# Two-layer graph network on one core: in the last block the one-hots become the weights, sums are turned back, and gathers are shared out anew

## The chip, the cores and the metric

The kernel runs on one core of one Trainium2 chip. Its time is device microseconds of that core, the median of several runs.

## The reference

There are 12500 nodes with 128 features each and 400000 edges, sorted by destination. Destinations are squared uniform numbers, so low nodes have many edges. Layer 0 sums an edge network over each node's edges. Layer 1 is attention over the same edges, and this change lies in it:

```python
z_node = feats_node @ Wn.T
logits = z_src @ a_src + z_dst @ a_dst + z_edge @ a_e
e = leaky_relu(logits, 0.2)
alpha = softmax of e over the edges of one dst
h = segment_sum(alpha[:, None] * z_node[src], dst)
x = x + (layernorm(x) through relu) + h
```

## The kernel before, in words

Edges are taken in 625 groups of 640 (5 tiles of 128). The program is a chain of blocks; a block begins on every engine only when all engines have left the one before it. Layer 0's loop, the node loops (one of them is L755, another the table loop that writes `z_table`), and then these:

- The lookup block finds a score for each edge's source by one-hot products in bf16 (L1036). VectorE picks from the results.
- The softmax block computes alpha, mainly by long scans on VectorE, and ends with copies that turn alpha back into edge order (L1285).
- The dense block handles the first 200 groups, in 18 rounds: TensorE multiplies two one-hots for each of 128 nodes or pieces (L1447), then multiplies the counts with the whole table of z (L1454).
- The last block handles the other 425 groups. Each of its steps takes one group and one window of 64 destination columns. A group whose destinations span more than one window gets several steps; here 425 groups make 426 steps, in 71 turns of a hardware loop that handles RING = 6 steps. The loop reads its group and window numbers from a table into registers at the head of each turn (`steps_from`), on every engine that needs them.
- The final block adds `h` to `x` and stores it.

The 425 groups need z rows gathered by source. A gather is an indirect transfer that GpSimd issues, five for a group (`gather_group`, L953). From their buffer the rows are stored contiguously in `stage`, from where the last block's SyncE loads them again (`rows`), up to six steps ahead. GpSimd has time in the earlier blocks, so the gathers are shared out by hand: EARLY groups in the lookup block, MIDDLE in the softmax block, LATE in the dense block, the rest in the last block. GpSimd waits for the store of a buffer before it gathers into it again (GROWS = 4 buffers). Each block waits for its own stores before it closes. Behind its gathers in the last block GpSimd handles the dense block's result in 18 piece rounds (L1601, L1602, L1605), one behind the other.

In a step of the last loop VectorE builds five weighted one-hots (`weighted`, L1657: 128 edges x 64 columns, alpha where the column is the edge's destination), HALF = 3 steps ahead of their use; TensorE multiplies them:

```python
ins = pe.matmul(ps_s[u][:, 0:W], rows[:, u, j, :], hot[:, u, j, :],
                start=(j == 0), stop=(j == TILES - 1))
```

The gathered rows (128 x 128) are the weights and the one-hot (128 x 64) is what moves; the result has 128 features x 64 columns, the layout of `h_t`, and VectorE adds it there (L1676). VectorE also computes offsets (L1649) and copies alpha (L1651) for the step six ahead. ScalarE only issues the stores of the gathered groups in this block. A float32 product is two instructions in the trace.

Of the kernel before, what the change touches and what calls it, by code (L numbers as in the profile page):

```python
# [5 lines left out]
ALU = mybir.AluOpType  # L6
# [6 lines left out]
P = 128  # L13
TILES = 5
GROUP = TILES * P
W = 64
# [9 lines left out]
LOOK = 5  # L26
GROWS = 4
DENSE_STRIPS = 40
EARLY = 130
MIDDLE = 12  # L30
LATE = 170
HOTS = 32
QUAD = 4

# [1 line left out]
def bass_gnn(nc, x, src, dst, src_el, dst_el, ea16, ea64, w_emb, b_emb, w_lin, b_lin, wn, we, wa, out, x_part=125):  # L36
# [66 lines left out]
    with whole:  # L103
# [15 lines left out]
        waits_passed = sem(whole, "waits_passed")  # L119
        gath_in = [sem(whole, f"gath_in{u}") for u in range(GROWS)]  # L120
        staged = [sem(whole, f"staged{u}") for u in range(GROWS)]
        jumps_set, piece_in, piece_added = (sem(whole, n) for n in ("jumps_set", "piece_in", "piece_added"))
        dst_e = tensor(whole, "dst_e", [P, n_tiles])
        r_e = tensor(whole, "r_e", [P, n_tiles])
# [1413 lines left out]
        with ExitStack() as sums:  # L1538
            h_t = tensor(sums, "h_t", [D, n_pad])
            with ExitStack() as c:  # L1540
# [51 lines left out]
                @block.gpsimd  # L1592
                def _(pool):
                    pool.iota(cols[:, :], [[1, W]], 0, 0, allow_small_or_imprecise_dtypes=True).then_inc(const1, 1)
                    pool.memset(h_t[:, n_pad // 2:n_pad], 0.0).then_inc(zeroed, 1)
                    for n in range(GC - G0, n_groups - G0):
                        pool.wait_ge(staged[n % GROWS], 16 * (n // GROWS))
                        gather_group(pool, G0 + n, gath[:, n % GROWS], gath_in[n % GROWS])
                    batches = pool.value_load(counts[0:1, 3:4], min_val=-(-DT // P), max_val=NB)
                    with pool.Fori(0, batches) as i:  # L1600
                        pool.dma_start(piece_h[:, :], hp_tab[bass.ds(i * P, P)]).then_inc(piece_in, 16)  # L1601
                        pool.dma_start(piece_i[:, :], idx_tab[bass.ds(i * P, P)]).then_inc(piece_in, 16)  # L1602
                        pool.wait_ge(piece_in, i * 32 + 32)
                        alone(pool)
                        pool.indirect_dma_start(x1_table, bass.IndirectOffsetOnAxis(ap=piece_i[:, 0:1], axis=0), piece_h[:, :], None,  # L1605
                                                compute_op=ALU.add).then_inc(piece_added, 16)
                        pool.wait_ge(piece_added, i * 16 + 16)
                        alone(pool)

                @block.scalar  # L1610
                def _(act):
                    act.sem_inc(ready, GC)
                    for n in range(GC - G0, n_groups - G0):
                        act.wait_ge(gath_in[n % GROWS], 80 * (n // GROWS + 1))
                        act.dma_start(stage[n], gath[:, n % GROWS, :, :].rearrange("p j d -> p (j d)")
                                      ).then_inc(staged[n % GROWS], 16)
                        if n > GC - G0:
                            act.wait_ge(staged[(n - 1) % GROWS], 16 * ((n - 1) // GROWS + 1))
                            act.sem_inc(ready, 1)
                    act.wait_ge(staged[(n_groups - G0 - 1) % GROWS], 16 * ((n_groups - G0 - 1) // GROWS + 1))  # L1620
                    act.sem_inc(ready, 1)

                @block.tensor
                def _(pe):
                    n = tail_iterations(pe)
                    with pe.Fori(0, n) as i:
                        for u in range(RING):
                            s = i * RING + u
                            pe.wait_ge(rows_in[u], i * 16 + 16)
                            pe.wait_ge(hot_set, s + 1)  # L1630
                            pe.wait_ge(added, s + 1)
                            for j in range(TILES):
                                ins = pe.matmul(ps_s[u][:, 0:W], rows[:, u, j, :], hot[:, u, j, :],  # L1633
                                                start=(j == 0), stop=(j == TILES - 1))
                            ins.then_inc(summed, 1)

                @block.vector
                def _(v):
                    v.sem_inc(added, RING)
                    v.memset(h_t[:, 0:n_pad // 2], 0.0).then_inc(zeroed, 1)  # L1640
                    v.wait_ge(zeroed, 2)
                    v.wait_ge(const1, 1)
                    n = tail_iterations(v)
                    s0 = first_step(v)

                    def scalars(entry, at, u):

                        g = group_of(v, entry, G0)
# [12 lines left out]
                    at = step_at(v, s0, 0)  # L1661
                    first = steps_from(mybir.EngineType.DVE, at, RING, G0)
                    for u in range(RING):
                        scalars(first[u], at, u)
# [107 lines left out]
```

## Time and profile before

| | us |
|---|---|
| runs shown | 5154.38, 5161.78, 5162.1; median 5161.78 |
| profiled execution | 5177.2 |
| its span | 5175.5 |
| TensorE busy in the span | 3879.7 (75%) |
| VectorE busy | 3668.8 (71%) |
| GpSimd busy | 2969.4 (57%) |
| ScalarE busy | 823.8 (16%) |

A share of busy time is a mean over blocks with different limits. So the blocks are read one by one: which engine leaves a block last, and what a loop's turn consists of. PEclk, the granted clock, is the share of TensorE's full clock that was granted; its two levels are 1.2 GHz (0.50) and 2.4 GHz (1.00), and values between them are means of the two. A releaser behind "<-" names what ended an engine's idle time; "issue" is idle time in which the engine waited for nothing that the profile shows, such as the reading of registers.

### The profile page before, as it was taken

How to read it: one execution, taken by the hardware profiler on the slowest of the kernel's cores; microseconds unless marked ns; L12 is line 12 of the kernel's file. 1: busy time of each engine (PE TensorE's matmuls, PEld its weight loads, DVE VectorE, ACT ScalarE, POOL GpSimd, SP SyncE). 2: the span in 40 equal slices, each digit the busy share in tenths (PEclk: the TensorE clock that was granted, in tenths of full speed). 3: DMA queues.
4: the chain of work that ended last, by engine and by line, in shares of the span. 5: the costliest groups of instructions: out<-in, count | busy, mean ns of one | idle time of the engine just before them, and what ended most of it. 6: DMA issues, size and time to landing. Idle time of an engine off the chain costs nothing. (4 is left out here: it accounts for less than half of the span.)

```text
span 5175.5 us, 131836 instructions
## 1 busy us (share of the span) xinstructions
PE 3879.7 (75%) x30315; PEld 3436.2 (66%) x30315; DVE 3668.8 (71%) x17875; ACT 823.8 (16%) x2220; POOL 2969.4 (57%) x3061
## 2 busy tenths in 40 slices
PE   0177777777735777777608999999999788888887
PEld 0155555555624666666507998889999688888886
DVE  5466666666636999999968888888887555555555
ACT  0033333333420000000002222222222000000000
POOL 0165555555217777777487777777720777775200
PEclk9599999999766776776658888889888555555555
DMA  2244444444234777777524433434310677776546
GB/s 96 95 115 115 115 115 114 114 114 114 73 109 112 189 210 209 210 209 209 153 99 138 108 104 109 107 105 107 107 49 5 206 230 232 230 230 197 144 131 186
DMA packets 513784, 726.56 MB, mean 140 GB/s; under 512 B 100437, under 2 KB 362978, under 8 KB 512476
## 3 DMA queue, kind: packets, MB, share of 16 engines
q1 hardware_dynamic: 364524, 489.21, 30.3%
q0 software_dynamic: 74944, 141.94, 13.1%
q10 hardware_dynamic: 74182, 94.24, 5.0%
q14 instruction: 125, 1.02, 0.1%
q8 instruction: 9, 0.15, 0.0%
HBM read 553.76 MB, written 171.14 MB: 140 GB/s over the span
## 5 line engine op out<-in xcount | busy, mean ns | idle before, releaser
L953 POOL DMA_INDIRECT gath<-z_table,src_g x2125 | 2105.5, 991 | 695.8 <-issue 647.1
L1633 PE MATMUL ps_w<-hot,rows 128*128 128x64 f32 x4260 | 927.4, 422 | 190.2 <-DVE hot L1657 190.2
L1633 PEld LDWEIGHTS ps_w<-hot,rows 128*128 128x128 f32 x4260 | 914.1, 332 | 203.6 <-DVE hot L1657 203.6
L1036 PE MATMUL ps_q<-q_part,low_hot 128*128 128x98 bf16 x9375 | 724.0, 249 | 293.5 <-DVE low_hot L1068 280.9
L1036 PEld LDWEIGHTS ps_q<-q_part,low_hot 128*128 128x128 bf16 x9375 | 608.5, 121 | 409.1 <-DVE low_hot L1068 409.1
L1447 PE MATMUL ps_a<-high_hot,low_hot 128*128 128x98 f32 x4608 | 815.9, 333 | 25.0 <-DVE high_hot L1490 7.8
L1076 DVE SCALAR_TENSOR_TENSOR picked<-high_row,high_e,ps_q 128x98 bf16<-128x98 f32 x3125 | 788.2, 312 | 24.8 <-PE ps_q L1036 1.4
L1447 PEld LDWEIGHTS ps_a<-high_hot,low_hot 128*128 128x128 f32 x4608 | 717.6, 229 | 122.8 <-issue 45.3
L1490 DVE TENSOR_SCALAR high_hot<-count_row,digit_c,alpha_c 128x98 f32<-128x98 f32 x2304 | 786.2, 341 | 0.0
L576 POOL TENSOR_TENSOR product<-edge_f,v_edge 128x320 f32<-128x320 f32 x630 | 618.6, 1001 | 278.7 <-DVE r_e L689 268.7
L1489 DVE TENSOR_SCALAR low_hot<-count_row,digit_c 128x128 f32<-128x128 f32 x2304 | 655.9, 285 | 130.1 <-PE ps_a L1447 66.0
L637 PEld LDWEIGHTS ps_s<-hot,hid 128*65 128x65 f32 x6300 | 472.2, 141 | 323.2 <-ACT hid L589 204.0
L628 PE MATMUL ps_u<-w_emb_x,ea 128*128 128x320 f32 x1262 | 494.8, 474 | 208.9 <-DMA ea<-in_ea 135.6
L637 PE MATMUL ps_s<-hot,hid 128*65 128x64 f32 x6300 | 488.1, 226 | 153.7 <-ACT hid L589 150.0
L665 DVE TENSOR_TENSOR hot<-cols,offs 128x320 f32<-128x320 f32 x633 | 339.8, 537 | 298.1 <-ACT offs L595 167.1
L1657 DVE TENSOR_SCALAR hot<-cols,offs,alpha_s 128x64 f32<-128x64 f32 x2145 | 526.5, 330 | 0.0
L1676 DVE TENSOR_TENSOR h_t<-h_t,ps_w 128x64 f32 x426 | 93.9, 221 | 469.1 <-issue 384.5
L1454 PE MATMUL ps_h<-z_all,piece_a 128*128 128x128 f32 x3528 | 398.8, 276 | 0.0
L1454 PEld LDWEIGHTS ps_h<-z_all,piece_a 128*128 128x128 f32 x3528 | 398.0, 193 | 0.0
L589 ACT ACTIVATE hid<-ps_u 128x320 f32<-128x320 f32 x631 | 275.2, 436 | 690.6 <-PE ps_u L628 558.0
L1401 ACT ACTIVATE piece_a<-ps_a 128x392 f32<-128x392 f32 x576 | 283.1, 497 | 552.5 <-PE ps_a L1447 543.8
L628 PEld LDWEIGHTS ps_u<-w_emb_x,ea 128*128 128x128 f32 x1262 | 195.0, 195 | 235.9 <-issue 232.0
(299 smaller groups left out, 2495.1 us busy)
## 6 DMA issues: line engine op xcount, KB each, us to landing
rows<-stage SPq DMA_DIRECT2D x432, 320.0 KB
edge_f<-in_ea SPq DMA_DIRECT2D x636, 160.0 KB, 2.2
low_b<-lo_tab SPq DMA_DIRECT2D x625, 160.0 KB
stage<-gath ACTq DMA_DIRECT2D x243, 320.0 KB
stage<-gath SPq DMA_DIRECT2D x182, 320.0 KB
gath<-z_table,src_g POOLq DMA_INDIRECT x2125
ea<-in_ea SPq DMA_DIRECT2D x636, 40.0 KB, 1.8
xn<-in_x SPq DMA_DIRECT2D x1, 6250.0 KB
```

Of the source, the lines that this page charges most:

```text
L576: pool.tensor_tensor(product[:, u % 2, :, :], edge_f[:, u, :, :], v_all, ALU.mult).then_inc(product_set, 1)
L628: pe.matmul(ps_u[u % 2][:, 0:TILES * H], ea[:, u, :], w_emb_x[:, :], start=True, stop=True).then_inc(embedded, 1)
L637: ins = pe.matmul(ps_s[u][0:H + 1, 0:W], hid[:, u % 2, j, :], hot[:, u, j, :], start=(j == 0), stop=(j == TILES - 1))
L953: pool.indirect_dma_start(rows[:, j, :], None, z_table, bass.IndirectOffsetOnAxis(ap=src_g[:, t:t + 1], axis=0)).then_inc(rows_in, 16)
L1036: ins = pe.matmul(ps_q[u][:, j * HI:(j + 1) * HI], low_hot[:, u, j * P:(j + 1) * P], q_part[:, k, :], start=(k == 0), stop=(k == 2))
L1076: ins = v.scalar_tensor_tensor(out=picked[:, u, j, :], in0=high_row[:, :], scalar=high_e[:, bass.ds(t, 1)], in1=ps_q[u][:, j * HI:(j + 1) ...
L1447: pe.matmul(ps_a[k // QUAD % 4][:, at:at + HI], low_hot[:, k % HOTS, :], high_hot[:, k % HOTS, :], start=True, stop=True).then_inc(piece_d ...
L1454: ins = pe.matmul(ps_h[:, 0:D], piece_a[:, h, :], z_all[:, h, :], start=(h == 0), stop=(h == HI - 1))
L1489: v.tensor_scalar(low_hot[:, k % HOTS, :], count_row[:, :], digit_c[:, 0, k:k + 1], None, ALU.is_equal)
L1490: v.tensor_scalar(high_hot[:, k % HOTS, :], count_row[:, 0:HI], digit_c[:, 1, k:k + 1], alpha_c[:, k:k + 1], ALU.is_equal, ALU.mult).then_ ...
L1633: ins = pe.matmul(ps_s[u][:, 0:W], rows[:, u, j, :], hot[:, u, j, :], start=(j == 0), stop=(j == TILES - 1))
L1657: ins = v.tensor_scalar(hot[:, u, j, :], cols[:, :], offs[:, u, j:j + 1], alpha_s[:, u, j:j + 1], ALU.is_equal, ALU.mult)
```

## The change

In the last block the operands of the product trade places: the one-hots (128 x 64) are the weights and the gathered rows (128 x 128) move. The sum of a step then has 64 columns x 128 features. ScalarE copies it from its bank to `window`, TensorE turns it back by a transpose into another bank (`ps_d`), one step later than the products (at the end of a turn at once), and VectorE adds that to `h_t`. Three banks hold sums and three hold turned ones. ScalarE computes the offsets and copies alpha, so VectorE reads six table entries a turn and not twelve. GpSimd issues the stores of the block itself, two groups behind the gather, and counts a group as ready once its store has landed, four groups behind. EARLY, MIDDLE and LATE go from 130, 12, 170 to 136, 24, 205; 60 groups and not 113 are left to the last block.

```diff
-EARLY = 130
-MIDDLE = 12
-LATE = 170
+EARLY = 136
+MIDDLE = 24
+LATE = 205
...
+                offs_base = tensor(c, "offs_base", [P, n_table])
+                window = tensor(c, "window", [W, HALF, D])
-                ps_s = [bank(c, f"ps_w{i}") for i in range(RING)]
+                ps_s = [bank(c, f"ps_w{i}", 512, W) for i in range(HALF)]
+                ps_d = [bank(c, f"ps_d{i}") for i in range(HALF)]
...
                 @block.gpsimd
-                    for n in range(GC - G0, n_groups - G0):
-                        pool.wait_ge(staged[n % GROWS], 16 * (n // GROWS))
-                        gather_group(pool, G0 + n, gath[:, n % GROWS], gath_in[n % GROWS])
+                    def store_group(n):
+                        pool.wait_ge(gath_in[n % GROWS], 80 * (n // GROWS + 1))
+                        pool.dma_start(stage[n], gath[:, n % GROWS, :, :].rearrange("p j d -> p (j d)")).then_inc(stored[n % GROWS], 16)
+                    def announce(n):
+                        pool.wait_ge(stored[n % GROWS], 16 * ((n - (GC - G0)) // GROWS + 1))
+                        pool.sem_inc(ready, 1)
+                    pool.sem_inc(ready, GC)
+                    for n in range(GC - G0, n_groups - G0 + GROWS):
+                        if n >= GC - G0 + GROWS:
+                            announce(n - GROWS)
+                        if n < n_groups - G0:
+                            gather_group(pool, G0 + n, gath[:, n % GROWS], gath_in[n % GROWS])
+                        if GC - G0 + 2 <= n < n_groups - G0 + 2:
+                            store_group(n - 2)
...
                 @block.scalar
-                    act.sem_inc(ready, GC)
-                    for n in range(GC - G0, n_groups - G0):
-                        act.wait_ge(gath_in[n % GROWS], 80 * (n // GROWS + 1))
-                        act.dma_start(stage[n], ...).then_inc(staged[n % GROWS], 16)
...
+                    def scalars(entry, at, s, u):
+                        g = group_of(act, entry, G0)
+                        act.wait_ge(hot_set, s + 1)
+                        alone(act)
+                        act.activation(offs[:, u, :], dst_e[:, bass.ds(g * TILES, TILES)], ACT.Identity,
+                                       bias=offs_base[:, bass.ds(at + u, 1)]).then_inc(scalars_set, 1)
+                        act.activation(alpha_s[:, u, :], alpha_e[:, bass.ds(g * TILES, TILES)], ACT.Copy).then_inc(scalars_set, 1)
...
+                    with act.Fori(0, n) as i:
+                        at = step_at(act, s0, i + 1)
+                        steps = steps_from(mybir.EngineType.Activation, at, RING, G0)
+                        for u in range(RING):
+                            s = i * RING + u
+                            act.wait_ge(summed, s + 1)
+                            act.activation(window[:, u % HALF, :], ps_s[u % HALF][:, 0:D], ACT.Copy).then_inc(copied, 1)
+                            scalars(steps[u], at, s + RING, u)
...
                 @block.tensor
+                    def turn(s, u):
+                        pe.wait_ge(copied, s + 1)
+                        pe.wait_ge(added, s + 1)
+                        alone(pe)
+                        pe.transpose(ps_d[u % HALF][:, 0:W], window[:, u % HALF, :], ident[0:W, 0:W]).then_inc(turned, 1)
...
                             pe.wait_ge(rows_in[u], i * 16 + 16)
-                            pe.wait_ge(hot_set, s + 1)
-                            pe.wait_ge(added, s + 1)
+                            pe.wait_ge(hot_set, s + (RING + 1))
                             for j in range(TILES):
-                                ins = pe.matmul(ps_s[u][:, 0:W], rows[:, u, j, :], hot[:, u, j, :],
+                                ins = pe.matmul(ps_s[u % HALF][:, 0:D], hot[:, u, j, :], rows[:, u, j, :],
                                                 start=(j == 0), stop=(j == TILES - 1))
                             ins.then_inc(summed, 1)
+                            if u:
+                                turn(s - 1, u - 1)
+                        turn(i * RING + (RING - 1), RING - 1)
...
                 @block.vector
+                    v.tensor_scalar(offs_base[:, :], base_f[:, :], -1.0, None, ALU.mult).then_inc(const1, 1)
-                        v.tensor_tensor(offs[:, u, :], dst_e[:, bass.ds(g * TILES, TILES)],
-                                        base_f[:, bass.ds(at + u, 1)].to_broadcast([P, TILES]), ALU.subtract).then_inc(scalars_set, 1)
-                        v.tensor_copy(alpha_s[:, u, :], alpha_e[:, bass.ds(g * TILES, TILES)]).then_inc(scalars_set, 1)
...
-                        steps = steps_from(mybir.EngineType.DVE, at, 2 * RING, G0)
+                        steps = steps_from(mybir.EngineType.DVE, at, RING, G0)
...
-                            v.wait_ge(summed, s + 1)
-                            v.wait_ge(added, s + RING)
-                            v.tensor_tensor(h_t[:, bass.ds(b, W)], h_t[:, bass.ds(b, W)], ps_s[u][:, 0:W], ALU.add).then_inc(added, 1)
                             weighted(s + HALF, (u + HALF) % RING)
-                            scalars(steps[u + RING], at + RING, u)
+                            v.wait_ge(turned, s + 2)
+                            v.wait_ge(added, s + HALF)
+                            v.tensor_tensor(h_t[:, bass.ds(b, W)], h_t[:, bass.ds(b, W)], ps_d[u % HALF][:, 0:W], ALU.add).then_inc(added, 1)
```

## Rows read from the trace of the kernel before

**Rows 1.** Windows: us, busy PE PEld DVE ACT POOL, granted clock, DMA share, GB/s

```profile
230.00:1360.00 1130.00, 834.49 (x7562) 638.02 (x7562) 685.24 (x1893) 434.04 (x1373) 664.10 (x734) 0.98 0.41 114
...
1543.00:2571.00 1028.00, 724.43 (x9376) 608.69 (x9376) 951.59 (x6884) 0.00 (x0) 745.00 (x751) 0.69 0.70 191
2705.00:4021.00 1316.00, 1259.10 (x8398) 1156.80 (x8398) 1082.98 (x4942) 308.10 (x669) 837.47 (x852) 0.86 0.34 95
4040.00:5132.00 1092.00, 922.90 (x4241) 909.57 (x4240) 624.65 (x3408) 0.00 (x0) 574.56 (x609) 0.50 0.65 197
```

**Rows 2.** Timeline of VectorE in the last loop: start us, us, instruction

```profile
4040.32 0.22 DVE L1676 TENSOR_TENSOR h_t<-h_t,ps_w 128x64 f32 x1 [2.46 <-PE ps_w L1633]
...
4352.04 0.22 DVE L1676 TENSOR_TENSOR h_t<-h_t,ps_w 128x64 f32 x1 [4.36 <-issue]
4352.19 1.21 DVE L1657 TENSOR_SCALAR hot<-cols,offs,alpha_s 128x64 f32<-128x64 f32 x5
4353.32 0.16 DVE L1649 TENSOR_TENSOR offs<-dst_e,base_f 128x5 f32 x1
...
4353.46 0.21 DVE L1676 TENSOR_TENSOR h_t<-h_t,ps_w 128x64 f32 x1
...
5121.70 0.22 DVE L1676 TENSOR_TENSOR h_t<-h_t,ps_w 128x64 f32 x1 [4.37 <-issue]
```

**Rows 3.** Groups of instructions in the last loop: busy us, mean ns, idle before

```profile
L1676 DVE TENSOR_TENSOR h_t<-h_t,ps_w 128x64 f32 x425 | 93.7, 221 | 468.4 <-issue 384.5 <-PE ps_w L1633 83.9
...
L1601 POOL DMA_DIRECT2D piece_h<-hp_tab x18 | 10.2, 564 | 57.6 <-DMA x_table<-piece_h,piece_i 49.5 <-issue 8.1
```

**Rows 4.** Timeline of TensorE: table loop, dense stretch, last loop

```profile
1478.81 0.70 PE L899 MATMUL ps_h<-ident,scaled 125*128 125x125 f32 x5
...
2789.27 22.05 PE L1454 MATMUL ps_h<-z_all,piece_a 128*128 128x128 f32 x196
...
4353.46 13.06 PE L1633 MATMUL ps_w<-hot,rows 128*128 128x64 f32 x60 [1.17 <-DVE hot L1657]
```

**Rows 5.** Timeline of GpSimd at the ends of its gathers

```profile
2571.80 4.01 POOL L953 DMA_INDIRECT gath<-z_table,src_g  x1 [48.02 <-POOLq L962]
...
2705.20 0.24 POOL L1360 IOTA count_row<- 128x128 f32 x1 [5.22 <-POOLq L1093]
...
2705.91 0.95 POOL L953 DMA_INDIRECT gath<-z_table,src_g  x1 [0.38 <-issue]
...
3801.25 0.94 POOL L953 DMA_INDIRECT gath<-z_table,src_g  x1 [0.30 <-issue]
...
4732.67 0.94 POOL L953 DMA_INDIRECT gath<-z_table,src_g  x1 [0.30 <-issue]
...
4893.42 1.66 POOL L1605 DMA_INDIRECT x_table<-piece_h,piece_i  x1 [2.59 <-DMA piece_i<-idx_tab]
```

**Rows 6.** Timelines of GpSimd and VectorE in the softmax stretch

```profile
2576.11 7.28 POOL L953 DMA_INDIRECT gath<-z_table,src_g  x1 [0.30 <-issue]
...
2682.99 0.68 DVE L1285 COPY r_e<-ps_v 128x500 f32<-128x500 f32 x1 [0.67 <-PE ps_v L1191]
```

**Rows 7.** The first layer's waits and offsets, and ScalarE's copy in the dense stretch

```profile
DVE hot L665 <- issue: 131.0, 52, 2.9
...
L595 ACT ACTIVATE offs<-dst_e,minus_base x636: 282/290/301, 232.1 to 1359.5; 128x5 f32 x159
...
L1408 ACT ACTIVATE h_rows<-ps_h 128x128 f32<-128x128 f32 x18 | 5.0, 277 | 372.4 <-PE ps_h L1454 372.4
```

**Rows 8.** Windows: the loop L755, the table loop, the last loop gathering and not

```profile
1374.00:1410.00 36.00, 35.54 (x157) 33.82 (x156) 30.26 (x90) 26.09 (x79) 0.00 (x0) 0.50 0.00 0
1482.00:1486.00 4.00, 3.53 (x31) 3.19 (x30) 2.29 (x8) 2.73 (x7) 0.62 (x2) 1.00 0.36 108
4030.00:4730.00 700.00, 583.20 (x2680) 574.94 (x2680) 399.11 (x2159) 0.00 (x0) 529.49 (x560) 0.50 0.75 231
4905.00:5125.00 220.00, 189.24 (x871) 186.42 (x871) 124.57 (x691) 0.00 (x0) 0.00 (x0) 0.50 0.42 130
```

More of the change, by code:

```diff
@@ L121, in bass_gnn @@
         staged = [sem(whole, f"staged{u}") for u in range(GROWS)]
+        stored = [sem(whole, f"stored{u}") for u in range(GROWS)]
         jumps_set, piece_in, piece_added = (sem(whole, n) for n in ("jumps_set", "piece_in", "piece_added"))
@@ L1548, in bass_gnn @@
                 piece_i = tensor(c, "piece_i", [P, 1], I32)
-                ps_s = [bank(c, f"ps_w{i}") for i in range(RING)]
+                offs_base = tensor(c, "offs_base", [P, n_table])
+                window = tensor(c, "window", [W, HALF, D])
+                ps_s = [bank(c, f"ps_w{i}", 512, W) for i in range(HALF)]
+                ps_d = [bank(c, f"ps_d{i}") for i in range(HALF)]
+                copied, turned = sem(c, "copied"), sem(c, "turned1")
                 const1, zeroed, ready = sem(c, "const1"), sem(c, "zeroed1"), sem(c, "ready")
@@ L1611, in _ @@
                 def _(act):
-                    act.sem_inc(ready, GC)
-                    for n in range(GC - G0, n_groups - G0):
-                        act.wait_ge(gath_in[n % GROWS], 80 * (n // GROWS + 1))
[L1615 to L1621, printed above, removed]
+                    n = tail_iterations(act)
+                    s0 = first_step(act)
+                    def scalars(entry, at, s, u):
[5 more added lines that the diff above has]
+                        act.activation(alpha_s[:, u, :], alpha_e[:, bass.ds(g * TILES, TILES)], ACT.Copy).then_inc(scalars_set, 1)
+                    act.wait_ge(const1, 2)
+                    at = step_at(act, s0, 0)
+                    first = steps_from(mybir.EngineType.Activation, at, RING, G0)
+                    for u in range(RING):
+                        scalars(first[u], at, u, u)
+                    with act.Fori(0, n) as i:
+                        at = step_at(act, s0, i + 1)
+                        steps = steps_from(mybir.EngineType.Activation, at, RING, G0)
+                        for u in range(RING):
+                            s = i * RING + u
+                            act.wait_ge(summed, s + 1)
+                            act.activation(window[:, u % HALF, :], ps_s[u % HALF][:, 0:D], ACT.Copy).then_inc(copied, 1)
+                            scalars(steps[u], at, s + RING, u)
                 @block.tensor
@@ L1625, in _ @@
                     n = tail_iterations(pe)
+                    def turn(s, u):
[3 more added lines that the diff above has]
+                        pe.transpose(ps_d[u % HALF][:, 0:W], window[:, u % HALF, :], ident[0:W, 0:W]).then_inc(turned, 1)
+                    pe.sem_inc(turned, 1)
+                    pe.sem_inc(added, 1)
                     with pe.Fori(0, n) as i:
@@ L1629, in _ @@
                             pe.wait_ge(rows_in[u], i * 16 + 16)
-                            pe.wait_ge(hot_set, s + 1)
-                            pe.wait_ge(added, s + 1)
+                            pe.wait_ge(hot_set, s + (RING + 1))
                             for j in range(TILES):
-                                ins = pe.matmul(ps_s[u][:, 0:W], rows[:, u, j, :], hot[:, u, j, :],
+                                ins = pe.matmul(ps_s[u % HALF][:, 0:D], hot[:, u, j, :], rows[:, u, j, :],
                                                 start=(j == 0), stop=(j == TILES - 1))
                             ins.then_inc(summed, 1)
+                            if u:
+                                turn(s - 1, u - 1)
+                        turn(i * RING + (RING - 1), RING - 1)
                 @block.vector
                 def _(v):
-                    v.sem_inc(added, RING)
+                    v.sem_inc(added, HALF - 1)
+                    v.sem_inc(hot_set, RING)
+                    v.tensor_scalar(offs_base[:, :], base_f[:, :], -1.0, None, ALU.mult).then_inc(const1, 1)
                     v.memset(h_t[:, 0:n_pad // 2], 0.0).then_inc(zeroed, 1)
                     v.wait_ge(zeroed, 2)
-                    v.wait_ge(const1, 1)
+                    v.wait_ge(const1, 2)
                     n = tail_iterations(v)
                     s0 = first_step(v)
-                    def scalars(entry, at, u):
-                        g = group_of(v, entry, G0)
-                        v.tensor_tensor(offs[:, u, :], dst_e[:, bass.ds(g * TILES, TILES)],
-                                        base_f[:, bass.ds(at + u, 1)].to_broadcast([P, TILES]), ALU.subtract).then_inc(scalars_set, 1)
-                        v.tensor_copy(alpha_s[:, u, :], alpha_e[:, bass.ds(g * TILES, TILES)]).then_inc(scalars_set, 1)
                     def weighted(s, u):
@@ L1659, in weighted @@
                         ins.then_inc(hot_set, 1)
[L1661 to L1664, printed above, removed]
                     for u in range(HALF):
```

## The prediction, made before the change was run

> **What bounds the kernel now.** I read the granted clock and busy time by stage first [rows 1]. The span is 5175.5 us. The change touches four stretches: lookup (1543 to 2571), softmax (2571 to 2705), dense (2705 to 4021) and the last block's loop (4040 to 5132). That loop is 1092 us long, TensorE is busy for 923 of them, and its granted clock is 0.50 throughout, the lower of the two levels. Then I read VectorE's timeline in this loop [rows 2]. One turn of the loop handles six steps; from the first add of turn 1 (4040.32) to the first add of turn 71 (5121.70) are 70 turns, 1081.4/70 = 15.45 us each. In a turn VectorE works through six steps at 1.42 us (4352.04 to 4353.46: an add 0.15, five one-hots 1.13, offsets and alpha 0.14) and sits idle at the head of the turn (4.36 us in the turn shown), where it reads twelve table entries into registers; the mean is 384.5/70 = 5.5 us [rows 2, 3]. 6 x 1.42 + 5.5 = 14.0. TensorE runs the 60 product instructions of six steps in 13.06 us without a break, having waited 1.17 us for one-hots before the run shown and 2.4 a turn on the mean (15.45 - 13.06) [rows 4]. So neither engine alone sets 15.45: VectorE needs 14.0, TensorE 13.06, and with one-hots only three steps ahead their pauses add 1.45 us to the busier one.
>
> The third view is GpSimd's timeline at the ends of the blocks [rows 5], for the gathers that the change redistributes. The first gather of the softmax stretch is at 2571.80, after 48.0 us of idle: the lookup stretch's gathers were over at 2523.8. In the softmax stretch VectorE's last copy ends at 2683.7 [rows 6], yet the next block's first GpSimd instruction, at 2705.20, comes only 5.2 us after the last gather's end at 2700.0: this stretch is bound by its 12 gathered groups already. In the dense stretch the gathers end at 3802.2, while TensorE is busy for 1259 us of the stretch [rows 1].
>
> **The change, part by part.**
>
> *Gather shares.* A group is five gathers, each 0.94 us and 0.30 us behind the one before, some 1.25 us apart, 6.25 a group where nothing disturbs them [rows 5]. Lookup: 6 more groups at the dense stretch's dearer 6.45 (below) are 39 us behind 2523.8, so 2563, and 5.2 to close: 2568, under 2571. I take 0, bounds 0 and +3. Softmax: 12 more groups, 60 gathers. VectorE is through by then, so nothing stretches them, and nothing covers them: 60 x 1.25 = +75.0 us. Hidden they would be only if VectorE or the others ended later, and those are done at 2684. Bounds +72 and +80. Dense: 850 gathers took 2705.91 to 3802.2, 6.449 us a group; 205 groups are 1322.0 us, and 5.2 to close make 1327.3 against the stretch's present 1316, so GpSimd becomes its bound by +11.7. Bounds +8 (the 35 added groups at 6.25 and a shorter close) and +16. Together +87. Last block: 60 groups instead of 113.
>
> *Stores moved to GpSimd.* Each group's store is now issued by GpSimd's queue. The nearest row is its small load L1601, 0.56 us for 128 runs of 512 bytes [rows 3]; the stores have 128 runs of 2560 bytes. Between 0.56 and five times that a group, 60 groups take 60 x (6.25 + 0.56 to 2.8) = 409 to 543 us, and the 18 piece rounds behind them 163 us (from the last gather's end at 4733.6 to 3.5 us behind the last round's scatter at 4893.4, as a round is 9.1 long) [rows 5]: GpSimd is through by 572 to 706 us of a loop that I put at 767. Cost 0 as long as that holds; a loop under 706 us would need the smaller price. With the old 113 groups it would have been 706 + 163 = 869: without the redistribution GpSimd would bind the new loop. That is what it buys. A store queued behind gathers delays no reader: group 365 + k is ready at about 7k us and wanted at 1.8 x (365 + k).
>
> On the row: in the softmax stretch one gather took 7.28 us instead of 0.94, and the first there 4.01, while VectorE worked on its long rows [rows 5, 6]; the last gather of the last loop took 0.94. The Trainium skill, "DMA: Bandwidth & Descriptors", section "SWDGE vs HWDGE vs iDMA", speaks against this move: plain transfers belong on SyncE's and ScalarE's queues, because GpSimd has to write the descriptors and VectorE can lock it out. By it the stores could stretch in the last loop; the trace bears the lock-out out in the softmax stretch and not in this loop, and both readings leave the sum above as it is while GpSimd ends before the loop.
>
> *VectorE.* Offsets and alpha leave it: 0.14 of 1.42 us a step. One-hots (1.13) and the add (0.14 to 0.15) stay: 6 x 1.27 = 7.6 a turn. It reads six entries a turn instead of twelve. The nearest row is the first layer's loop, where VectorE reads six: 131.0 us over 52 heads = 2.5, longest 2.9 [rows 7]. Bounds 2.5 and the present 5.5; I take 2.8. VectorE's turn: 10.4.
>
> *ScalarE*, idle in this loop until now but for store issues, gets three small operations a step: the window's copy at 0.28 (L1408, a larger one) and two of 0.29 (the first layer's L595, the same 128 x 5 form) [rows 7]: 6 x 0.86 = 5.2, and six entries at the head, 2.8 as on VectorE: 8.0 a turn, under VectorE's 10.4. Behind its head stand the copy of step 0, for which TensorE's turning back waits.
>
> *TensorE.* Weights are now 64 columns, what moves is 128. At the upper clock the row is L1454, 128 x 128 on 128 x 128: 196 in 22.05 us, 112.5 ns each [rows 4]. A step is 10 of them, 1.125, and one transpose; the nearest is L899, five in 0.70, so 0.14 each [rows 4]. Six steps 7.6 us, and once a turn, behind the sixth step, it waits uncovered for ScalarE's copy: 0.28 and two hand-overs, an estimate of 0.7. 8.3 a turn. At the lower clock nothing is gained: the step's products stay at the present 2.18 (13.06/6), and with a transpose at 0.2 a turn is 13.06 + 1.2 + 0.7 = 15.0.
>
> So the change turns on the granted clock. Rows for it [rows 1, 8]: the old loop (64 columns moving onto 128 of weights) stood at 0.50 even through unbroken runs of 13.06 us. L1454 (128 onto 128) ran at the pace of the upper level. The first layer's loop stood at 0.98 over 1130 us although TensorE was busy for only 834 of them; it multiplies onto weights of 65 columns with all 128 rows (L637) between wide products (L628). The loop L755 stood at 0.50 while busy for 35.5 of 36 us, with operands of 65 rows and 125 columns of weights. In rows the new loop is like L1454 and L637 and unlike L755; in what moves it is like L1454 and unlike the old loop; in its half-wide weights it is like L637, which stood at 0.98. I take the upper level.
>
> The Trainium skill, "TensorE: Matmul & The Clock Gate", section "Part 4: PE-mode transpose", says that transposes do not count toward the busy clock; by that, one transpose a step could hold the loop at the lower level, and the sum would be that of the second rival. The table loop, which has five of L899's transposes to ten product instructions, stood at 1.00 [rows 8], against it.
>
> *Sum.* A turn: VectorE 10.4, and 0.4 for its waits on the turned-back sums (TensorE's turn is now 2.1 us shorter than VectorE's and not 0.9, so less than the present 1.45; chosen, bounds 0 and 1.45) = 10.8. Over 71 turns (15.45 - 10.8) x 71 = -330. Head of the block: ScalarE prepares the scalars during VectorE's 5.34 us memset, -4. Gather shares +87. Total -247. The profiled execution's own time is 5177.2 (span 5175.5), so 4930; it lies 15.4 above the median 5161.8, on which the same saving gives **4915**. A measurement of this kernel tells 0.2%, 10 us, from no change.
>
> **Rivals.**
> 1. *The pauses add up.* ScalarE's head pause delays the copy, TensorE waits, VectorE waits for the sum: turns of 11.8 to 14.3. For it: the old loop lost 1.45 over its busier engine. Or transfers: DMA was 0.75 busy while gathering and 0.42 with row loads alone [rows 8]; loads at 1.8 us a step instead of 2.6 raise the latter to 0.61, with gathers at their old 0.33 that is 0.94, for some 450 us. 11.8 to 14.3 us a turn give 4990 to 5160.
> 2. *The clock stays at 0.50* (the other side). Turns of 15.0: -32 and +83 (87 less the 4 at the head) is 5213, slower. Its place is the five products of a step; it decides from 15.45 - 83/71 = 14.28 us a turn on. For it: no row has 64-column weights alone. Against: L637, and nothing else that L755 shares with the new loop.
> 3. *The softmax stretch hides its 12 groups* (the change of shares is free): 75 less, 4840. Against: GpSimd is last there by 16 us [rows 5, 6].
>
> **From cases to numbers.** Forecast (turns 10.0 to 11.8) 0.62, own range 4858 to 4986. Rival 1: 0.18. Rival 2: 0.12. Rival 3: 0.04. Turns under 10.0: 0.04. The range 4840 to 5100 leaves out rival 2, the slow end of rival 1 (0.03) and part of the fastest turns, under 0.2 together. Faster: all of the forecast, of 3 and of short turns, and nearly all of rival 1: 0.86; same 0.02; slower 0.12.
>
> **What the profile after would show.** Granted clock 0.9 or more in the last loop; turns near 10.8 us from first add to first add; heads of 2.5 to 3 us on VectorE; TensorE at about 1.13 us a step and waiting for one-hots or copies; a softmax stretch near 209 us (133.9 + 75) with GpSimd last; a dense stretch near 1328 with no idle GpSimd at its end; GpSimd done before the loop is. Wrong it would be by a clock of 0.50, by heads still at 5 us, or by row loads that land late.

## The result and the profile after

The new kernel takes 4898.39 us (median of 4 runs, 4894.01 to 4900.58) against 5161.94 (4 runs, 5154.38 to 5166.08) for the kernel before on the same chip: a ratio of 0.9488, 95% interval 0.9476 to 0.9499. That is 263.6 us less; 4915 was forecast. The profiled execution took 4899.31 us, with a span of 4897.7 where before had 5175.5.

The windows by stage, for comparison with [rows 1, 8]: lookup, softmax, dense and last loop; then the last loop while groups are gathered, and while rows are only loaded. The columns are us, busy PE PEld DVE ACT POOL, granted clock, DMA share and GB/s.

```profile
1543.00:2573.00 1030.00, 726.57 (x9376) 611.11 (x9376) 951.90 (x6884) 0.00 (x0) 774.05 (x781) 0.69 0.72 194
2573.00:2781.00 208.00, 16.90 (x74) 14.05 (x74) 98.82 (x55) 6.41 (x6) 166.83 (x121) 0.52 0.25 84
2781.00:4107.00 1326.00, 1259.71 (x8398) 1159.88 (x8398) 1083.39 (x4942) 308.88 (x669) 1008.63 (x1027) 0.85 0.39 112
4127.50:4842.00 714.50, 607.29 (x4601) 506.04 (x4601) 531.17 (x2512) 271.38 (x1256) 359.06 (x403) 0.99 0.78 249
4128.00:4500.00 372.00, 314.29 (x2396) 261.86 (x2394) 275.49 (x1302) 140.70 (x651) 289.25 (x325) 1.00 0.86 286
4715.00:4840.00 125.00, 107.41 (x819) 89.61 (x820) 94.86 (x453) 48.33 (x225) 0.00 (x0) 1.00 0.64 198
```

The last loop now stands at a granted clock of 0.99, the upper of the two levels, where it stood at 0.50. The softmax stretch is the only one that grew much.

GpSimd's timeline at the ends of its gathers, as in [rows 5]: the bracket is its idle time before the instruction.

```profile
2573.70 3.99 POOL L954 DMA_INDIRECT gath<-z_table,src_g  x1 [10.88 <-POOLq L963]
...
2780.96 0.24 POOL L1361 IOTA count_row<- 128x128 f32 x1 [4.21 <-POOLq L1094]
...
4107.31 0.18 POOL L1599 IOTA cols<- 128x64 f32 x1 [4.19 <-POOLq L1292]
...
4495.44 0.59 POOL L1604 DMA_DIRECT2D stage<-gath  x1
...
4502.30 0.59 POOL L1604 DMA_DIRECT2D stage<-gath  x1
...
4537.09 1.67 POOL L1625 DMA_INDIRECT x_table<-piece_h,piece_i  x1 [3.17 <-DMA piece_i<-idx_tab]
...
4710.51 1.65 POOL L1625 DMA_INDIRECT x_table<-piece_h,piece_i  x1 [4.22 <-DMA piece_i<-idx_tab]
```

Read downwards. The softmax stretch lasts from 2573.70 to 2780.96, 207.3 us, and its end comes 4.2 us behind GpSimd's last gather, so GpSimd is last there. The dense stretch ends in the same way at 4107.31, after 1326.4 us, so GpSimd is its bound too. In the last block a group takes 6.86 us (4495.44 to 4502.30: five gathers and a store of 0.59). The piece rounds take (4710.51 - 4537.09)/17 = 10.2 us each. GpSimd is through near 4714, some 140 us before the loop's last add.

VectorE's timeline in the loop, as in [rows 2]: the first add of turn 1, a run of steps, and the first add of turn 71.

```profile
4127.52 0.22 DVE L1716 TENSOR_TENSOR h_t<-h_t,ps_d 128x64 f32 x1 [1.32 <-PE ps_d L1668]
...
4841.42 0.21 DVE L1716 TENSOR_TENSOR h_t<-h_t,ps_d 128x64 f32 x1
4841.55 1.20 DVE L1700 TENSOR_SCALAR hot<-cols,offs,alpha_s 128x64 f32<-128x64 f32 x5
4842.66 0.21 DVE L1716 TENSOR_TENSOR h_t<-h_t,ps_d 128x64 f32 x1
4845.08 1.21 DVE L1700 TENSOR_SCALAR hot<-cols,offs,alpha_s 128x64 f32<-128x64 f32 x5 [2.21 <-issue]
4846.20 0.21 DVE L1716 TENSOR_TENSOR h_t<-h_t,ps_d 128x64 f32 x1
```

Seventy turns took 718.7 us, 10.27 each, down from 15.45. A step is 1.24 (4841.42 to 4842.66). The waits in the loop show what is left (engine, line, what it waited for: us in total, times, longest; VectorE's rows from 4130 to 4840, TensorE's from 4127.5 to 4842):

```profile
DVE hot L1700 <- ACT alpha_s L1642: 82.8, 28, 3.8
DVE hot L1700 <- issue: 67.1, 30, 2.9
PE ps_d L1668 <- ACT window L1656: 60.3, 133, 1.4
DVE hot L1700 <- ACT offs L1640: 30.4, 11, 3.6
DVE h_t L1716 <- PE ps_d L1668: 2.4, 3, 1.3
```

VectorE waited 2.4 us in all for turned-back sums. The three rows of L1700 are its heads, the idle time at the start of a turn: 180.3 us over 69 of them, 2.6 a turn. Two of the rows name ScalarE, but only because ScalarE happened to write something just before; the scalars that the head's step needs were written in the turn before.

### The profile page after: what moved, and what is told of

The parts are those of the page before. It is cut to its first block and busy times, and to the rows that moved or that the text cites. A ratio compares the mean times of both kernels' runs of the same rounds, so it can differ in the third digit from the quotient of the medians.

```text
span 4897.7 us, 134923 instructions
## 1 busy us (share of the span) xinstructions
PE 3577.7 (73%) x30741; PEld 3046.3 (62%) x30741; DVE 3589.6 (73%) x17012; ACT 1103.7 (23%) x3510; POOL 3012.3 (62%) x3121
## 5 line engine op out<-in xcount | busy, mean ns | idle before, releaser
L1700 DVE TENSOR_SCALAR hot<-cols,offs,alpha_s 128x64 f32<-128x64 f32 x2145 | 523.3, 325 | 184.1 <-ACT alpha_s L1642 82.8
L1678 PE MATMUL ps_w<-rows,hot 128*64 128x128 f32 x4260 | 546.0, 278 | 79.5 <-DVE hot L1700 67.9
L1678 PEld LDWEIGHTS ps_w<-rows,hot 128*64 128x64 f32 x4260 | 460.1, 138 | 110.8 <-DVE hot L1700 89.2
L690 DVE TENSOR_REDUCE r_e<-product 128x320 f32 x630 | 303.5, 482 | 46.1 <-issue 18.7
```

What stands on the lines that cost most here:

```text
L1678: ins = pe.matmul(ps_s[u % HALF][:, 0:D], hot[:, u, j, :], rows[:, u, j, :], start=(j == 0), stop=(j == TILES - 1))
```

## Experiments

The kernel before ran beside each group of runs, with medians of 5165.8 to 5167.8 us; ratios are to these. The groups ran on different chips, so small differences between kernels of two groups are read from the ratios. A turn is worked out as above, from the first add of turn 1 to the first add of turn 71.

**The gather shares alone**, on the old kernel:

```
-EARLY = 130
-MIDDLE = 12
-LATE = 170
+EARLY = 136
+MIDDLE = 24
+LATE = 205
```

> Only the gather shares of the change (136, 24, 205) on the old kernel; its last block stays as it was. Theory (the shares cost what the stretches ahead of the last block showed in the trace of after: +1.9, +73.9 and +11.4, and the old loop takes nothing from fewer gathers, since VectorE and TensorE set its turn): 5162 + 87 = 5249 us, turns of 15.45. Rival (the old loop was slowed by the gathers beside it: it ran 2680 product instructions in 700 us while gathering, 3.83 a us, and 871 in 220 us with row loads alone, 3.96 a us; 331 us less of gathering give 11 back): 5238 us. If the price is paid in full the ratio is 1.015 to 1.017.

Measured: 5245.53 us, ratio 1.0148 (1.0131 to 1.0165), 76 more by the profiled spans. The rival holds: the last block's first add came 85.0 us later (4125.29 against 4040.32), and the loop gave 8.6 back, with turns of 15.33 instead of 15.45 (first adds of turns 1 and 71 at 4125.29 and 5198.07). So the shares by themselves are a loss.

**Scalars on ScalarE, old operands**:

```
-  ins = pe.matmul(ps_s[u % HALF][:, 0:D], hot[:, u, j, :], rows[:, u, j, :], ...)
+  ins = pe.matmul(ps_s[u][:, 0:W], rows[:, u, j, :], hot[:, u, j, :], ...)
-  act.activation(window[:, u % HALF, :], ps_s[u % HALF][:, 0:D], ACT.Copy)
-  turn(s - 1, u - 1)
```

> The new kernel with the old order of operands (one-hots move, gathered rows are weights, sums added straight, nothing copied or turned back); offsets and alpha stay on ScalarE, stores on GpSimd, shares as in the change. Theory: granted clock 0.50 as in the old loop, TensorE's 13.06 us a turn are the bound and VectorE's 10.4 leave it no pause: turns of 13.1 to 13.5, so 2.8 to 3.2 more than the 10.27 of after, times 71: 5100 to 5130 us. Rival (the old loop's 1.45 of pauses come back on top): turns of 14.5, 5199 us.

**Operands swapped, scalars on VectorE**:

```
-  steps = steps_from(mybir.EngineType.DVE, at, RING, G0)
+  steps = steps_from(mybir.EngineType.DVE, at, 2 * RING, G0)
   v.tensor_tensor(h_t[...], h_t[...], ps_d[u % HALF][:, 0:W], ALU.add)
+  scalars(steps[u + RING], at + RING, u)
```

> The new kernel with offsets and alpha back on VectorE, which reads twelve table entries a turn again; ScalarE only copies the windows. Operands swapped, sums turned back, stores on GpSimd and shares as in the change. Theory: clock at the upper level, VectorE alone sets the turn: six steps at 1.39 (a step of 1.245 in the trace of after and 0.14 for the two small operations) and 4.4 to 5.5 of head are 12.7 to 13.9, taken as 13.3, so 3.0 more than after, times 71: 5113 us. Rival (with TensorE busy for only 8.6 of 13.3 us the clock goes to 0.50, its products take 13 us a turn and more): turns of 15, 5234 us.

Measured: 5084.66 us (ratio 0.9838, 0.9822 to 0.9855) and 5250.28 us (1.0154, 1.0137 to 1.0171). The windows over both loops, the one with the scalars moved first, then the one with the operands swapped:

```profile
4130.00:5030.00 900.00, 896.40 (x4192) 894.63 (x4191) 559.22 (x2514) 165.42 (x836) 357.09 (x400) 0.50 0.66 198
```

```profile
4130.00:5200.00 1070.00, 758.85 (x4603) 635.12 (x4600) 636.88 (x3340) 113.62 (x419) 357.36 (x400) 0.83 0.55 167
```

With the scalars moved, TensorE is busy for 896 of 900 us: it is the bound, the turn is 12.91, and the clock stays at 0.50 although it hardly pauses. This is the theory, a little below its range. With the operands swapped the turn is 15.34, as long as with the shares alone, and my 13.3 missed. The timelines of TensorE and then of VectorE there, in the steps behind one of VectorE's heads, show where the time goes.

```profile
4493.95 1.31 PE L1658 MATMUL ps_w<-rows,hot 128*64 128x128 f32 x10 [2.88 <-DVE hot L1686]
...
4495.51 2.40 PE L1658 MATMUL ps_w<-rows,hot 128*64 128x128 f32 x10
...
4498.13 1.61 PE L1658 MATMUL ps_w<-rows,hot 128*64 128x128 f32 x10
```

```profile
4496.59 0.21 DVE L1706 TENSOR_TENSOR h_t<-h_t,ps_d 128x64 f32 x1
...
4498.42 0.22 DVE L1706 TENSOR_TENSOR h_t<-h_t,ps_d 128x64 f32 x1 [0.35 <-PE ps_d L1648]
...
4500.17 0.22 DVE L1706 TENSOR_TENSOR h_t<-h_t,ps_d 128x64 f32 x1
```

Ten products take 1.31 us, then 2.40, then 1.61, and the clock averages 0.83. VectorE's own 6 x 1.39 and heads of 5.3 (369.3 us over 70) are 13.6. The other 1.7 are of two kinds: 0.7 a turn of waits for turned-back sums (52.0 us over the 70 turns, 0.35 in the line shown and at most 0.89), and longer steps beside such waits, as the 1.75 from 4498.42 to 4500.17. That the lower clock makes TensorE late, and that VectorE waits for this reason, is read from the two timelines; no run holds the clock up in this kernel to test it. In one table:

| kernel (shares 136, 24, 205 but for the first) | turn, us | clock in the loop | median, us |
|---|---|---|---|
| before (130, 12, 170) | 15.45 | 0.50 | 5161.9 |
| shares alone | 15.33 | 0.50 | 5245.5 |
| scalars moved | 12.91 | 0.50 | 5084.7 |
| operands swapped | 15.34 | 0.83 | 5250.3 |
| both (the change) | 10.27 | 0.99 | 4898.4 |

On top of the new shares, moving the scalars is worth 161 us alone. The swap is worth nothing alone (5 us more), and 186 on top of the moved scalars (4898.4 is from another chip, on which the kernel before took 5 us less). Neither is the cause by itself.

**The new kernel with the old shares** (130, 12, 170; the edit above backwards):

> The new kernel with the old gather shares (130, 12, 170), so 113 groups are gathered in the last block. Theory (GpSimd becomes the bound of the block): 113 groups at 6.85 us (five gathers and a store) are 774, 18 piece rounds at 10 are 180; it starts 87 us earlier, at 4020, and is through at 4983; with the 45 us behind the loop 5029 us, 131 more than the whole change. The loop itself keeps turns near 10.3 and ends near 4765. Rival (GpSimd's work is hidden or its rounds are quick once the loop is over, so the earlier start wins): 4898 - 87 = 4811 us.

Measured: 4993.71 us, ratio 0.9669 (0.9653 to 0.9685), 95 more than the change. VectorE's last add and its next work, and two of GpSimd's rounds between them:

```profile
4802.70 0.22 DVE L1716 TENSOR_TENSOR h_t<-h_t,ps_d 128x64 f32 x1
4952.00 1.45 DVE L1759 TENSOR_TENSOR h_in<-h_in,ps_f 128x512 f32<-128x512 f32 x2 [149.09 <-DMA h_in<-x_table]
```

```profile
4921.83 1.64 POOL L1625 DMA_INDIRECT x_table<-piece_h,piece_i  x1 [2.49 <-DMA piece_i<-idx_tab]
...
4929.82 1.65 POOL L1625 DMA_INDIRECT x_table<-piece_h,piece_i  x1 [2.50 <-DMA piece_i<-idx_tab]
```

GpSimd binds the block, as in the theory. It cost 35 us less than I put down, mainly because a round is 8.0 us once the loop has ended and not 10, and this execution's block began at 4007.7 and not at 4020. One part of the theory missed: the loop did not keep its pace to the end. It caught up with the gathers, turns 69 and 70 took 20.1 and 40.7 us, and its last add came at 4802.7 and not near 4765. TensorE's waits from 4027 to 4803 name the row loads:

```profile
PE ps_w L1678 <- DMA rows<-stage: 38.5, 9, 4.8
```

So with 113 groups left to the last block GpSimd also holds up the end of the loop, although its rounds alone set the time.

**Shares that fit the cover** (EARLY = 137, MIDDLE = 9, LATE = 203 in the new kernel):

> The new kernel with gather shares 137, 9, 203, so 76 groups are gathered in the last block. Theory (each stretch gets as many groups as its other engines cover, and the last block has room): the softmax stretch ends with VectorE's last copy plus 5 us to close, 117 us instead of 207.3, so -90; the dense stretch goes back to 1316, so -10; the lookup stretch stays. GpSimd needs 76 x 6.85 + 18 x 10 = 701 us of a last block of 745, so the loop keeps turns near 10.3. 4898 - 100 = 4798 us. Rival (the longer gathering stretches row loads and the piece rounds run over the loop's end): last block 20 to 40 us longer, 4820 to 4840 us.

Measured: 4810.42 us, ratio 0.9308 (0.9292 to 0.9323): 88 us less than the change, and the fastest kernel so far. GpSimd's timeline at the two closes:

```profile
2699.76 0.24 POOL L1361 IOTA count_row<- 128x128 f32 x1 [14.77 <-POOLq L1094]
...
4018.72 0.18 POOL L1599 IOTA cols<- 128x64 f32 x1 [9.47 <-POOLq L1292]
```

The softmax stretch is 122.2 us instead of 207.3 (2577.53 to 2699.76) and now leaves GpSimd idle at its end: the 12 added groups were bare cost. Turns were 10.30. The 12 us over my 4798 lie in the stretches (5 in softmax, 3 in dense, 4 in lookup) and not in the loop, where the rival had put them.

**What goes with the clock.** In the old kernel the products move 128 columns:

```
-  ins = pe.matmul(ps_s[u][:, 0:W], rows[:, u, j, :], hot[:, u, j, :], ...)
+  ins = pe.matmul(ps_s[u][:, 0:2 * W], rows[:, u, j, :], hot[:, u, j:j + 2, :] flattened, ...)
```

> The kernel before, with each product of the last block moving 128 columns instead of 64: the next tile's one-hots ride along and their sums are not used; the weights (gathered rows, 128 columns) and everything else stay. Theory A (the granted clock goes with what moves): the loop's clock rises towards 1.00, a product instruction takes 0.11 us instead of 0.22, TensorE's turn falls to 7 us, and VectorE with its twelve reads sets the turn as in the run with the operands alone: turns 14.2 to 15.4, so 5080 to 5162 us. Theory B (it goes with half-wide weights): clock 0.50, a product 0.22 us, time as before, 5162 us.

In the new kernel each product is cut in two that move 64:

```
+  for k in range(2):
-  matmul(ps_s[u % HALF][:, 0:D], hot[:, u, j, :], rows[:, u, j, :])
+  matmul(ps_s[u % HALF][:, k*W:(k+1)*W], hot[:, u, j, :], rows[:, u, j, k*W:(k+1)*W])
```

> The new kernel with each product of the last block cut into two that move 64 columns each (20 instructions a step instead of 10, the same sums); weights stay 64 columns wide. Theory A (the granted clock goes with what moves): clock 0.50 in the loop, 20 instructions of 0.11 to 0.21 us a step, TensorE's turn 15 to 27 us and the bound: 5230 us or more. Theory B (it goes with half-wide weights): clock 0.99, 20 instructions of 0.06 to 0.11 a step, TensorE's turn 8.6 to 15: 4898 to 5230 us.

Measured: 5088.76 us (0.9849, 0.9833 to 0.9866) and 4914.8 us (0.9518, 0.9502 to 0.9534). Windows of the first loop, one turn and 800 us, with two turns of TensorE's timeline; then a window of the second, with one step of TensorE's timeline:

```profile
4950.00:4964.00 14.00, 8.59 (x60) 8.40 (x60) 8.55 (x48) 0.00 (x0) 0.00 (x0) 0.87 0.52 152
4100.00:4900.00 800.00, 500.33 (x3346) 488.70 (x3346) 485.53 (x2672) 0.00 (x0) 523.96 (x556) 0.78 0.73 223
```

```profile
4952.85 8.59 PE L1633 MATMUL ps_w<-hot,rows 128*128 128x128 f32 x60 [4.22 <-DVE hot L1658]
4967.55 8.38 PE L1633 MATMUL ps_w<-hot,rows 128*128 128x128 f32 x60 [6.11 <-DVE hot L1658]
```

```profile
4200.00:4800.00 600.00, 525.05 (x7266) 471.81 (x7266) 445.06 (x2080) 224.72 (x1041) 303.56 (x341) 1.00 0.78 246
```

```profile
4783.26 1.38 PE L1679 MATMUL ps_w<-rows,hot 128*64 128x64 f32 x20
```

The first run fits A. The weights are 128 columns wide as before, yet the clock rose to 0.78 although TensorE stood still for 4 to 6 us at the head of each turn shown; the 60 products of a turn took 8.59 us instead of 13.06, and the turn fell to 14.27. The same run refutes B. The second run refutes A: products that move 64 columns onto weights of 64 stood at 1.00. Of the four pairs of widths only the old one, 64 moving onto 128, stayed at 0.50. A row of the kernel before pointed the same way, and the prediction named the line for its weights only: in the first layer's loop, at 0.98, L637 moves 64 columns, beside wide products.

```profile
L637 PE MATMUL ps_s<-hot,hid 128*65 128x64 f32 x6300 | 488.1, 226 | 153.7 <-ACT hid L589 150.0
```

So my argument in the prediction, from rows that shared one width or the other, reached the right level without the reason; which property decides is not settled by these runs. The first of them also shows that the swap is not the only way to the higher clock: with the old shares and the old order of operands it is 77 us under the kernel before. This form together with the moved scalars, which would need no turning back, was not run.

**Why turns alternate.** Behind the gathers, turns of the new loop go 9.8, 10.4, 9.8, 10.4. In the kernel of this run the step table stands twice in the last block, two entries apart, so that every turn can read its entries into registers from a multiple of four entries on:

```
+  step_al = tensor(c, "step_al", [1, 2 * n_table + 2], I32)
+  eng.snap(s + (s & 2) * (n_table // 2 + 1))      # where a turn's entries are read
```

> The new kernel with a second copy of the step table in the last block, shifted by two entries; every turn of the loop reads its six entries from the copy in which they begin at a multiple of four entries. In the trace of after the read of six entries into registers takes VectorE 0.81 us in one turn and 1.41 in the next, and turns alternate between 9.8 and 10.4 to 11.4; turns begin at entries 200 + 6i, so every second one is two entries off a multiple of four. Theory (the place of the entries makes the difference): all reads 0.81, all turns 9.8 to 9.9, 71 x 0.43 = 31 less, 2 us for the copies: 4869 us. Rival (the alternation comes from the loop or from three engines reading at once): nothing moves but the copies, 4900 us.

The reads of VectorE (count: shortest, median, longest ns) in the window 4720 to 4840, in the new kernel and in this one; then those of this one from 4200 to 4500, while groups are gathered:

```profile
L489 DVEq TENSOR_LOAD <-step_gb x12: 812/1112/1419, 4721.5 to 4832.1; - x12
```

```profile
L489 DVEq TENSOR_LOAD <-step_al x12: 806/808/816, 4726.1 to 4835.6; - x12
...
L489 DVEq TENSOR_LOAD <-step_al x29: 804/818/1858, 4205.8 to 4493.4; - x29
```

Measured: 4888.93 us, ratio 0.9459 (0.9443 to 0.9474), some 9 us less than the change. With row loads alone the cause is shown: six entries cost 0.81 us from a multiple of four on and 1.41 from two entries further on, and with every read at 0.81 all turns are 10.0. The gain is a third of what I forecast, for two reasons. The two register operations for the address lengthen the short heads from 2.2 to 2.4 us. And while groups are gathered the alternation stays, with turns near 10.0 and of mostly 10.3 to 11.2 and single reads of up to 1.86 us; what makes those reads long is not shown. Over all 70 turns the mean is 10.17. The Trainium skill, "Runtime: NRT & Kernel Launch", section "Instruction fetch mechanics", puts a register load (TENSOR_LOAD) at some 200 ns a register. Here, where the table lies on the chip, it is 135 or 235 by the place.

**Slack for TensorE**: sums turned back one step later, one-hots four steps ahead.

```
-  if u: turn(s - 1, u - 1)
+  if u > 1: turn(s - 2, u - 2)
+  for u in (RING - 2, RING - 1): turn(i * RING + u, u)
-  weighted(s + HALF, (u + HALF) % RING)
+  weighted(s + 4, (u + 4) % RING)
```

> The new kernel with one more step of slack on both sides of TensorE: a step's sums are turned back behind the products of the second step after it and not of the next, and VectorE writes one-hots four steps ahead instead of three. In the trace of after TensorE waits up to 1.4 us a turn for ScalarE's window copy (60.3 us in the loop), because ScalarE reads its six entries just then. Theory (VectorE alone sets the turn: 6 x 1.245 and 2.8 of head are 10.27, and it waited 4 us in all for turned sums): nothing moves, 4898 us within 5. Rival (TensorE's waits come back in VectorE's turn): up to 0.4 of 10.27 less, 4870 us.

Measured: 4891.78 us, ratio 0.9473 (0.9456 to 0.949), an interval that overlaps the change's; turns are 10.21. TensorE's waits for window copies fell from 60.3 us to 12.7:

```profile
PE ps_d L1669 <- ACT window L1657: 12.7, 67, 0.3
```

At most a quarter of the rival's 28 us came with it, so VectorE alone sets the turn, to within 0.1 us.

**Both improvements together**, shares 137, 10, 204 and the second table:

> Gather shares 137, 10, 204 (74 groups in the last block) together with the shifted copy of the step table. With shares 137, 9, 203 the softmax stretch left GpSimd 14.8 us idle at its end and the dense stretch 9.5, where 4.2 is what a stretch needs to close, so one group more in each is free; the time is then that of the run with those shares, 4810, less the 10 us that the aligned reads gave (4899 to 4889): 4800 us. Rival (GpSimd, which was through 30 us ahead of the loop, now binds a shorter loop, or the two gains overlap): 4806 us or more.

Measured: 4807.91 us, ratio 0.9307 (0.929 to 0.9325), not to be told from the 4810.42 of the new kernel with shares 137, 9, 203. The 4800 did not come; the rival's 4806 or more did. Turns are 10.17 and not 10.30, but the softmax stretch took 125.0 us and not 122.2 with its tenth group, and the dense one 1320.2 and not 1319.0, with GpSimd as its bound (4.8 us to close).

## The prediction, step by step

In the profiled spans, the first add of turn 1 came 87.2 us later (forecast 87 - 4 = 83), the 70 turns behind it took 718.7 - 1081.4 = -362.7 (forecast -330, over 71 turns), and the rest behind the first add of turn 71 took 2.3 less. That is -277.8 in all, where the forecast was -247.

- **Lookup.** +1.9 (2571.80 to 2573.70), forecast 0 to 3. It lies in the range, but one execution can't test so small a term: six others with EARLY = 136 had the stretch's end at 2571.9 to 2575.5, and two others with 130 at 2565.7 and 2569.5.
- **Softmax.** 207.3 - 133.4 = +73.9, forecast +75 with GpSimd last. Right; the run with 9 groups shows that this cost can be had back.
- **Dense.** 1326.4 - 1316.0 = +10.3, forecast +11.7: 205 groups at 6.45 us and 4.2 to close. Right.
- **Stores.** A store took 0.59 us, with 0.30 before the next gather; that is near the nearest row and not five times it. GpSimd was through 607 us into the block, forecast 572 to 706, so the stores cost nothing. The redistribution did buy what I said it would, and it is worth 95 us net. The Trainium skill, "DMA: Bandwidth & Descriptors", section "SWDGE vs HWDGE vs iDMA", has it that VectorE can hold such stores up; the trace shows longer gathers beside VectorE's work in the softmax stretch (4.0 us for the first instead of 0.94), and nothing of the kind in this loop.
- **Head of the block.** Forecast -4, measured +1.1. The forecast missed an operation of its own change: VectorE first writes offs_base, 5.77 us, and only then clears h_t, and ScalarE waits for offs_base.

```profile
4107.52 5.77 DVE L1689 TENSOR_SCALAR offs_base<-base_f 128x896 f32<-128x896 f32 x1 [40.87 <-PEq L1292]
4114.56 5.34 DVE L1690 MEMSET h_t<- 128x6336 f32 x1 [1.27 <-issue]
```

- **VectorE's turn.** It was busy for 531.17 us in 69.6 turns, 7.63 each, forecast 7.6. Heads were 2.6, forecast 2.8. Waits for turned-back sums were 4.1 us from the block's start to its end, 0.06 a turn, forecast 0.4. The last two are mis-sized terms: with them a turn is 10.27 and not 10.8, 37 us over 70 turns. The block's head took 5 of that back, and so the sum missed by 31. The 2.8 was chosen above a reading of 2.5 that held only half of the first layer's heads; the other half is under ScalarE's name, 3.1 each, and both together give 2.8.

```profile
DVE hot L665 <- ACT offs L595: 167.1, 54, 3.1
```

- **ScalarE.** It was busy for 271.38/69.6 = 3.9 us a turn, forecast 5.2, because the three operations of a step take 0.65 together and not 0.86. This had no effect on the time.
- **TensorE.** It was busy for 8.7 us a turn, forecast 7.6. A step is 1.24 for ten products and 0.20 for the transpose (4806.25 to 4807.69 below), forecast 1.125 and 0.14. It waited 60.3/70 = 0.9 for window copies, forecast 0.7. These terms are mis-sized too, but VectorE's 10.27 covers them.

```profile
4806.25 1.30 PE L1678 MATMUL ps_w<-rows,hot 128*64 128x128 f32 x10
4807.49 0.27 PE L1668 MATMUL ps_d<-ident,window 64*128 64x64 f32 x1
4807.69 1.30 PE L1678 MATMUL ps_w<-rows,hot 128*64 128x128 f32 x10
```

- **Clock.** Forecast 0.9 or more, measured 0.99. The level was right, but the experiments did not bear out the reason given for it, so that it came out right was in part luck, and the largest term of the sum hangs on it. The same operands stood at 0.83 with the scalars on VectorE, so the two parts of the change need each other here as well. The Trainium skill, "TensorE: Matmul & The Clock Gate", section "Part 4: PE-mode transpose", by which a transpose does not count as busy time in the same way, would have allowed the second rival; a transpose in every step did not bring the clock down here.
- **That neither engine alone set the old 15.45.** Only half borne out. With VectorE's load taken away the turn was 12.91, close to TensorE's own 13.06. With TensorE's load taken away it should have been VectorE's 14.0 by the prediction's sum, and it was 15.34. Only both gave 10.27.
- **Rivals.** Rival 1 (pauses, or transfers) came in small: DMA is 0.86 busy while gathering, forecast 0.94, and turns are then 10.4 to 11.5, one of them 12.6, alternating with 9.8 to 9.9, against 10.4 and 9.8 with row loads alone. Rival 2 (the clock at 0.50) did not come. Rival 3 (12 groups hidden) is refuted.

## What to carry to other kernels

When two engines both stand near a loop's turn, price the relief of each alone and of both: here one alone gave 161 us, the other nothing, and both 347. Work that is shifted between stretches is free only up to the idle time that the engine shows at that stretch's end. One such reading (4.2 us to close, or more) tells how many pieces fit, and here it was worth another 88 us. Look at how a loop reads its indices: the heads, in which six entries are read into registers and checked, took a quarter of this turn. And when the level of the clock carries the sum, run the rows that would settle it, one property at a time.

## What the runs showed of the hardware

- A read of table entries into registers depends on where they begin: 0.81 against 1.41 us for six. In the old loop, with row loads alone, the read of twelve took VectorE 0.85 us in one turn and 2.74 in the next, and its turns alternated between 14.2 and 16.1 us, by the same 1.9. While groups were gathered the slowest such read was 3.79 us.

```profile
L488 DVEq TENSOR_LOAD <-step_gb x15: 846/852/2742, 4904.7 to 5117.1; - x15
```

- Unbroken work does not raise the granted clock by itself. The old operands stood at 0.50 with TensorE busy for 896 of 900 us, and the same weights with 128 columns moving reached 0.87 over a turn in which it was busy for 8.6 of 14.
- A product that moves 64 columns onto 64 columns of weights took about half of one that moves 128: 20 in 1.38 us against 10 in 1.31, both at the upper clock.
- A round of small loads and a scatter on GpSimd is 8.0 us once the loop has ended and 10.2 beside the loop's row loads.
